# A transformer layer on eight cores: the transfers of the last head pair and the order of the weight chunks

## The edit

w_out is loaded in four pieces and the six x tiles one by one from SyncE, at set places of the last pair's order, instead of from GpSimd. The chunk's places become four; the fourth lies where an x tile lies during LN1, so chunk 6 waits for the end of LN1, and later loads run four chunks ahead instead of three. LN1 does four chunks instead of three, the projection seven instead of eight after its first. VectorE's passes of chunk i alternate with those of chunk i + 2. The exponential's bias is an immediate. The second half of w_v and the second pair's q and k weights are loaded after the guard of chunk 1 instead of after the eighth x tile. The order of the gate rows changes, and chunk 52 waits for the q and k units of the pair before last.

```diff
-JOBS += [("g", 128 * r, 0, 1024, 1024 * r) for r in range(16)]
+JOBS += [("g", 128 * r, 0, 1024, 1024 * r)
+         for r in (8, 9, *range(8), *range(10, 16))]
-W_ATT, W_PAIR = 3, 7
+W_ATT, W_PAIR = 4, 7
+XB = [i % 3 if i < 6 else (i + 1) % 4 for i in range(NW)]
...
@@ SyncE @@
             def w_load(i):
                 m, r0, c, F, _ = JOBS[i]
-                if i >= 3:
-                    sp.wait_ge(w_sub, i - 2)
-                sp.dma_start(out=qx[i % 3].ap()[:, 0:F],
+                if i == 6:
+                    sp.wait_ge(act_xl, NT)
+                elif i >= 3:
+                    sp.wait_ge(w_sub, i - 2 if i < 6 else i - 3)
+                sp.dma_start(out=qx[XB[i]].ap()[:, 0:F],
...
             def w_slot(i):
-                if i + 3 < NW:
+                if i <= 3:
                     w_load(i + 3)
+                if 3 <= i < NW - 4:
+                    w_load(i + 4)
...
+                if i == 52:
+                    sp.wait_ge(pe_unit, UNIT_N["qk", NP - 2, 1, 3] + 1)
...
+            def load_wo(j):
+                sl = slice(2048 * j, 2048 * j + 2048)
+                if j == 0:
+                    sp.wait_ge(pe_unit, LAST_QK + 1)
+                    sp.wait_ge(l_wocast, 64)
+                sp.dma_start(
+                    out=wo.ap().rearrange("p c n -> p (c n)")[:, sl],
+                    in_=wo_d[:, sl]).then_inc(l_wo, 16)
+
+            def load_xt(i):
+                sp.dma_start(out=x_t[i][:], in_=x_v[:, ORDER[i], :]
+                             ).then_inc(l_xt[i], 16)
...
+                if t == NT + 1:
+                    w_slot(3)
...
                 if last:
                     scatter(p - 1)
+                    load_wo(0)
                 w_slot(w0 + 2)
                 if last:
                     spread(p - 1, 2 * p - 2)
+                    load_wo(1)
...
                 if last:
                     spread(p - 1, 2 * p - 1)
+                    load_wo(2)
+                    load_xt(0)
                 w_slot(w0 + 4)
                 if last:
                     block_scatter(0)
                     block_spread(0)
+                    load_wo(3)
+                    load_xt(1)
...
                     block_scatter(1)
                     block_spread(1)
+                    load_xt(2)
                 w_slot(w0 + 6)
...
             block_scatter(2)
             block_spread(2)
+            load_xt(3)
             w_slot(W_OUTP)
+            for b in range(4 * NP - 3, 4 * NP):
+                sp.wait_ge(l_den[b % 3], 64 * (b // 3 + 1))
+            load_xt(4)
+            load_xt(5)
             sp.wait_ge(pe_block, 4 * NP)
...
@@ ScalarE @@
-                    AFT.Exp, bias=nb12.ap(), scale=0.125
+                    AFT.Exp, bias=-12.0, scale=0.125
...
@@ VectorE @@
             def w_part(i, part):
 
+                more = i + 2 < NW
                 if part == 0:
                     w_add_(i)
+                    if more:
+                        w_reduce(i + 2)
+                elif part == 1:
                     w_sub_(i)
-                elif part == 1:
-                    if i + 2 < NW:
-                        w_reduce(i + 2)
+                    if more:
+                        w_recip(i + 2)
+                else:
                     w_out_(i)
-                elif i + 2 < NW:
-                    w_recip(i + 2)
-                    w_mul_(i + 2)
+                    if more:
+                        w_mul_(i + 2)
...
-            for t in range(-4, NT + 1):
+            for t in range(-4, NT + 4):
...
-                if t in (9, 13):
+                if t in (9, 13, 17):
                     rope0((t - 9) // 4)
...
@@ GpSimd @@
-            g.wait_ge(l_x[7], 16)
-            load_wv(1)
-            load_wqk(1)
             for i in range(W_ATT + 2):
                 w_guard_(i)
+                if i == 1:
+                    load_wv(1)
+                    load_wqk(1)
...
-                    if j == 0 and p == NP - 1:
-                        g.wait_ge(pe_unit, LAST_QK + 1)
-                        g.wait_ge(l_wocast, 64)
-                        g.dma_start(
-                            out=wo.ap().rearrange("p c n -> p (c n)"),
-                            in_=wo_d).then_inc(l_wo, 16)
-                    if 1 <= j <= 4 and p == NP - 1:
-                        load_xt(j - 1)
```

More of the change, by code:

```diff
@@ L63 @@
 MM_STEP = {0: 3, 128: 2, 256: 1, 384: 1}
+XB = [i % 3 if i < 6 else (i + 1) % 4 for i in range(NW)]
+XB_N = [16 * sum(1 for j in range(i + 1) if XB[j] == XB[i])
+        for i in range(NW)]
 def off_diag(qb, kc):
@@ L192, in build_nc @@
     l_rb = sems("l_rb", 2)
-    l_wx = sems("l_wx", 3)
+    l_wx = sems("l_wx", 4)
     l_wt = sems("l_wt", 2)
@@ L257, in build_nc @@
     bqk = misc("bqks", [128, 2 * NP], F32, 64)
-    nb12 = misc("nb12", [128, 1], F32, 4)
     st6 = misc("st6", [128, 2, 2, 6], F32, 96)
@@ L305, in build_nc @@
               for i in range(4)]
-    qx = [at(f"qx{i}", OFF_Q + 16384 + 4096 * i, [128, 1024], F32)
-          for i in range(3)]
+    qx = [at(f"qx{i}", OFF_Q + 16384 + 4096 * i if i < 3 else
+             OFF_Q + 12288, [128, 1024], F32) for i in range(4)]
     qy = [at(f"qy{i}", OFF_Q + 28672 + 4096 * i, [128, 1024], F32)
@@ L385, in w_load @@
                 m, r0, c, F, _ = JOBS[i]
-                if i >= 3:
-                    sp.wait_ge(w_sub, i - 2)
-                sp.dma_start(out=qx[i % 3].ap()[:, 0:F],
+                if i == 6:
[3 more added lines that the diff above has]
+                sp.dma_start(out=qx[XB[i]].ap()[:, 0:F],
                              in_=w_src[m][r0:r0 + 128, c:c + F]
-                             ).then_inc(l_wx[i % 3], 16)
+                             ).then_inc(l_wx[XB[i]], 16)
             def w_store(i):
@@ L752, in out_proj @@
                 if i == 0:
-                    te.wait_ge(l_wo, 16)
+                    te.wait_ge(l_wo, 64)
                 if i in (0, 4, 8):
@@ L878, in w_abs_ @@
                 c.wait_ge(w_mul, i + 1)
-                c.activation(qy[i % 2][:, 0:F], qx[i % 3][:, 0:F], AFT.Abs,
+                c.activation(qy[i % 2][:, 0:F], qx[XB[i]][:, 0:F], AFT.Abs,
                              scale=2.0 ** 22).then_inc(w_abs, 1)
@@ L1013, in _ @@
                                  ).then_inc(act_rstd1, 1)
-                if t in (6, 8, 11, 14):
-                    w_abs_((6, 8, 11, 14).index(t))
+                if t in (6, 8, 11, 14, 17):
+                    w_abs_((6, 8, 11, 14, 17).index(t))
             c.wait_ge(dve_const, 1)
@@ L1085, in w_reduce @@
                 F = JOBS[i][3]
-                v.wait_ge(l_wx[i % 3], 16 * (i // 3 + 1))
-                v.tensor_reduce(qs_bm[i % 4][:, 0:F // 16], blk(qx[i % 3], F),
+                v.wait_ge(l_wx[XB[i]], XB_N[i])
+                v.tensor_reduce(qs_bm[i % 4][:, 0:F // 16], blk(qx[XB[i]], F),
                                 AX.X, Alu.max, apply_absolute_value=True
@@ L1099, in w_mul_ @@
                 v.wait_ge(w_rcp, i + 1)
-                v.tensor_tensor(blk(qx[i % 3], F), blk(qx[i % 3], F),
+                v.tensor_tensor(blk(qx[XB[i]], F), blk(qx[XB[i]], F),
                                 bc16(qs_bm[i % 4], F), Alu.mult
@@ L1105, in w_add_ @@
                 F = JOBS[i][3]
-                u, y = qx[i % 3][:, 0:F], qy[i % 2][:, 0:F]
+                u, y = qx[XB[i]][:, 0:F], qy[i % 2][:, 0:F]
                 v.wait_ge(w_abs, i + 1)
@@ L1351, in residual2 @@
                                 Alu.add).then_inc(dve_y, 1)
-            v.memset(nb12[:], -12.0)
             v.memset(ones32[:], 1.0)
@@ L1377, in _ @@
                 last = p == NP - 1
-                if p == 0:
-                    rope0(2)
                 w_slot(w0)
@@ L1494, in load_wqk @@
                     in_=wqk_h[p]).then_inc(l_wqk[p % 2], 16)
-            def load_xt(i):
-                g.dma_start(out=x_t[i][:], in_=x_v[:, ORDER[i], :]
-                            ).then_inc(l_xt[i], 16)
             def x_guard_(t):
@@ L1531, in _ @@
                                     ).then_inc(l_wocast, 16)
-                    if j == 0 and p == NP - 1:
-                        g.wait_ge(pe_unit, LAST_QK + 1)
-                        g.wait_ge(l_wocast, 64)
-                        g.dma_start(
-                            out=wo.ap().rearrange("p c n -> p (c n)"),
-                            in_=wo_d).then_inc(l_wo, 16)
-                    if 1 <= j <= 4 and p == NP - 1:
-                        load_xt(j - 1)
[L1541 to L1546, removed]
+            for i in range(W_OUTP + 2, NW):
                 w_guard_(i)
```

## What the kernel has to compute

```python
x = x + attn(layernorm(x), Wq, bq, Wk, bk, Wv, bv, Wo, bo)   # x: 8 x 2048 x 1024, 16 heads of 64
x = x + ffn(layernorm(x), w_gate, w_up, w_down)              # hidden width 2816
# attn: rotary embedding on q and k, causal softmax(q k / 8) v, then @ Wo + bo

def fp4_quant_dequant(x):              # blocks of 16 along the last dim
    scale = max(max|x of the block| / 6, 1e-12)
    q = nearest of [0, .5, 1, 1.5, 2, 3, 4, 6] to |x / scale|
    return q * sign(x) * scale

def fp4_linear(x, w):
    return fp4_quant_dequant(x) @ fp4_quant_dequant(w).T

def ffn(x):
    h = silu(fp4_linear(x, w_gate)) * fp4_linear(x, w_up)
    return fp4_linear(h, w_down)
```

## Baseline

| | |
|---|---|
| time, median of 3 runs | 1206.13 us (1202.55 to 1214.04) |
| profiled execution, its own time | 1216.7 us |
| its span in the trace (slowest core, 6) | 1215.1 us |
| busy: TensorE, VectorE, ScalarE, GpSimd | 1065.7, 995.3, 720.3, 151.6 us |
| w_out, one transfer of 2048 KB, issue to landing | 31.0 us, issued at 531.6 us |
| x tiles on GpSimd's queue, 512 KB each, median | 12.8 us |
| chunk loads of 512 KB, 520 to 660 us, median | 7.7 us |
| one VectorE pass over a chunk | 1.18 to 1.19 us |
| projection matmuls, first and last start | 616.3 and 732.3 us |

### Profiler output for the unedited kernel

One profiled execution on the slowest core, in us unless ns is written; L12 is line 12 of the kernel. 1 busy time (PEld: TensorE's weight loads), 2 busy tenths in 40 slices (PEclk: granted clock), 3 DMA queues, 4 the chain that ended last, 5 costly groups with the idle time before them and its releaser, 6 DMA issues.

```text
span 1215.1 us, 17349 instructions; the slowest of 8 cores (1186.5 to 1215.1 us)
## 1 busy us (share of the span) xinstructions
PE 1065.7 (88%) x5640; PEld 420.0 (35%) x5640; DVE 995.3 (82%) x967; ACT 720.3 (59%) x920; POOL 151.6 (12%) x145
## 2 busy tenths in 40 slices
PE   1889999999999989882686768899999999999996
PEld 0343333333332222220122213444444444444442
DVE  4498888778888899973675775999999999999974
ACT  3577989898889887982632355434444444444430
POOL 1011111101111111111110000111111111111110
PEclk9999999999999897965687879999999999999998
DMA  9946686869788774689976684123333322233322
GB/s 207 253 101 162 139 152 151 145 154 154 186 155 186 130 165 106 150 107 131 145 184 185 192 264 140 33 68 68 68 80 68 67 68 68 67 68 76 86 54 58
DMA packets 185192, 153.14 MB, mean 126 GB/s; under 512 B 152848, under 2 KB 156944, under 8 KB 184336
## 3 DMA queue, kind: packets, MB, share of 16 engines
q1 hardware_dynamic: 177024, 126.86, 47.2%
q0 software_dynamic: 4912, 13.64, 7.7%
q10 hardware_dynamic: 3168, 11.54, 2.8%
HBM read 94.98 MB, written 25.82 MB: 99 GB/s over the span
## 4 chain that ended last, share of the span: by engine, by line
PE 50%; DMA 16%; DVE 14%; issue 11%; SPq 3%; ACT 3%; POOL 2%; DVEq 0%; ACTq 0%; POOLq 0%
PE ps L790 12%; PE ps L801 12%; PE ps L819 11%; PE ps L680 4%; PE ps L669 3%; DMA dn<-den 3%; DVE qx L1108 3%; DMA stg<-qq 3%; DMA rscr<-rn 3%; DVE qs_bm L1087 2%; PE ps L700 2%; PE ps L733 2%; POOL qs_bmc L1481 2%; DMA rb<-rscr 2%; DMA qx<-wd 2%
## 5 line engine op out<-in xcount | busy, mean ns | idle before, releaser
L902 ACT ACTIVATE PT<-ps,nb 128x1024 bf16<-128x1024 f32 (+1 forms) x320 | 307.4, 1003 | 40.8 <-PE ps L707 30.8
L790 PE MATMUL ps<-wgT,xqT 128*128 128x512 bf16 (+1 forms) x768 | 170.8, 366 | 8.1 <-DMA xqT<-xqb 7.4
L700 PE MATMUL ps<-qk 64*128 64x512 bf16 (+3 forms) x640 | 123.9, 381 | 57.3 <-ACT PT L902 56.1
L801 PE MATMUL ps<-wuT,xqT 128*128 128x512 bf16 (+1 forms) x768 | 167.8, 361 | 0.0
L819 PE MATMUL ps<-wdT,hqT 128*128 128x512 bf16 x704 | 160.2, 384 | 6.5 <-DMA hqT<-hqb 6.5
L1481 POOL TENSOR_SCALAR qs_bmc<-qs_bm 128x64 f32<-128x64 f32 (+1 forms) x68 | 80.9, 1190 | 578.5 <-DVE qs_bm L1087 578.5
L680 PE MATMUL ps<-xlT,wqk 128*128 128x512 bf16 x512 | 145.5, 385 | 0.0
L733 PE MATMUL ps<-PT,vat 128*64 128x512 bf16 (+3 forms) x640 | 129.1, 400 | 0.9 <-ACT vat L912 0.6
L978 ACT ACTIVATE h_u<-ps,rstd 128x512 f32<-128x512 f32 (+1 forms) x96 | 62.3, 649 | 103.2 <-PE ps L790 103.2
L982 ACT ACTIVATE h_y<-ps,rstd 128x512 f32<-128x512 f32 (+1 forms) x96 | 62.5, 651 | 77.8 <-PE ps L801 77.6
L766 PE MATMUL ps<-wo_b,vat 128*128 128x512 bf16 x256 | 75.0, 445 | 37.4 <-DVE x_t L1246 31.9
(11 more groups left out here) (92 smaller groups left out, 1313.7 us busy)
## 6 DMA issues: line engine op xcount, KB each, us to landing
qx<-wu SPq DMA_DIRECT2D x22, 512.0 KB, 4.2
qx<-wg SPq DMA_DIRECT2D x22, 512.0 KB, 5.4
x_a<-x SPq DMA_DIRECT2D x16, 512.0 KB, 20.2
qx<-wd SPq DMA_DIRECT2D x16, 512.0 KB, 4.5
out<-x_t SPq DMA_DIRECT2D x16, 512.0 KB, 2.8
sw<-qk SPq DMA_DIRECT2D x56, 128.0 KB, 2.4
rb<-rscr SPq DMA_DIRECT2D x28, 256.0 KB, 4.7
xscr<-x_t ACTq DMA_DIRECT2D x12, 512.0 KB, 3.7
```

The lines of the kernel that those rows point to most:

```text
L700: mm = te.matmul(ps[:, 512 * h + o:512 * h + 512], q[sl, 1, kc * 128:(kc + 1) * 128], q[sl, 0, qb * 512 + o:(qb + 1) * 512], start=True, s ...
L790: mm = te.matmul(g_bank[k][:, 0:cn], xqT[t % 2].ap()[:, kc, :], wgT.ap()[:, n0:n1, kc, :], start=(kc == 0), stop=(kc == KC - 1))
L801: mm = te.matmul(u_bank[k][:, 0:cn], xqT[t % 2].ap()[:, kc, :], wuT.ap()[:, n0:n1, kc, :], start=(kc == 0), stop=(kc == KC - 1))
L902: c.activation(PT[n % NPT].ap()[:, :, o:512], PS[n % 2].ap().rearrange("p (h f) -> p h f", h=2)[:, :, o:512], AFT.Exp, bias=nb12.ap(), sca ...
```

## A guess before measuring

The prediction took TensorE to wait for DMA in the last pair, and the projection for VectorE's residual. Sum: 1206 - 18 (last pair) - 10 (projection) - 5 (LN1) = 1173 us, range 1150 to 1197.

## Timing with the edit

Run time went down by 4.0%.

The changed kernel is faster: the ratio of its time to that of the kernel before is 0.960, 95% interval 0.954 to 0.965. Its undisturbed runs took 1156.9 to 1162.3 us, against a median of 1208.4 us before. Two further runs of 1243.2 and 1261.9 us, in which one die ran at a lower clock, are left out of the ratio. The profiled execution took 1156.9 us, its slowest core (1) 1155.4 us.

The account below looks back on a forecast made before the run.

Parts of the forecast that it names:

- The last pair, forecast 18 us by the queue: Last head pair: w_out and x moved off GpSimd's queue leave nothing of 31 us beside a gather; 18 of 20 us back.
- Pairs 4 to 6, forecast nothing: Head pairs 4 to 6 in attention: the prediction counted no gain there.
- The projection, forecast 10 us: Behind attention: chunk moved to LN1 saves 6 us; with a fourth place and alternated passes, 10 us expected.
- The scatter behind the 1.5 MB load, forecast to stay: Scatter queued behind a 1.5 MB load: its 15.79 us in the chain of waits was to stay.
- LN1, forecast 5 us by the later w_v: In LN1 the first weight tile, 23.81 us before, lands sooner because w_v's second half starts later: 5 us.
- The immediate bias, forecast nothing: The exponential's bias as an immediate: claimed to be worth nothing.

## Review

### Why the direction was right and the main term was the wrong one

**The main cause of the measured gain is the alternated order of VectorE's passes.** Put alone into the kernel before, it gives a ratio of 0.974, and taken out of the changed kernel it costs 2.3% (0.983 against 0.960), while the whole change gives 0.960. The prediction named this part only as an extra in the output projection. Of the 31 us that it gives alone, 10.5 lie in pairs 4 to 6, 14.8 in the last pair and 5.3 behind the last exponential. How it works is shown for pairs 4 to 6; for the last pair it stays open.

The way is seen in VectorE's own row. The next two fences are timelines of VectorE in the last pair (start us, duration us, line, operation), the first of the kernel before on core 7, from one reduce to the next, the second of the changed kernel on core 1:

```profile
525.51 1.21 DVE L1087 TENSOR_REDUCE qs_bm<-qx 128x64 f32<-128x1024 f32 x1
526.64 1.22 DVE L1123 SCALAR_TENSOR_TENSOR qq<-qy,qs_bmc 128x1024 bf16<-128x1024 f32 x1
528.24 0.55 DVE L1094 RECIPROCAL qs_bm<-qs_bmc 128x64 f32<-128x64 f32 x1 [0.39 <-POOL qs_bmc L1481]
528.89 1.22 DVE L1100 TENSOR_TENSOR qx<-qx,qs_bm 128x1024 f32<-128x1024 f32 x1
530.04 1.22 DVE L1108 SCALAR_TENSOR_TENSOR qx<-qy,qx 128x1024 f32<-128x1024 f32 x1
531.36 1.23 DVE L1115 SCALAR_TENSOR_TENSOR qy<-qy,qx 128x1024 f32<-128x1024 f32 x1
532.50 1.21 DVE L1087 TENSOR_REDUCE qs_bm<-qx 128x64 f32<-128x1024 f32 x1
```

```profile
508.60 1.21 DVE L1125 TENSOR_REDUCE qs_bm<-qx 128x64 f32<-128x1024 f32 x1
509.73 1.22 DVE L1153 SCALAR_TENSOR_TENSOR qy<-qy,qx 128x1024 f32<-128x1024 f32 x1
511.33 0.55 DVE L1132 RECIPROCAL qs_bm<-qs_bmc 128x64 f32<-128x64 f32 x1 [0.39 <-POOL qs_bmc L1519]
511.80 1.16 DVE L1161 SCALAR_TENSOR_TENSOR qq<-qy,qs_bmc 128x1024 bf16<-128x1024 f32 x1
512.88 1.21 DVE L1138 TENSOR_TENSOR qx<-qx,qs_bm 128x1024 f32<-128x1024 f32 x1
514.01 1.22 DVE L1146 SCALAR_TENSOR_TENSOR qx<-qy,qx 128x1024 f32<-128x1024 f32 x1
515.14 1.21 DVE L1125 TENSOR_REDUCE qs_bm<-qx 128x64 f32<-128x1024 f32 x1
```

A pass that doesn't need its neighbour starts 1.13 to 1.15 us after it (1.08 behind the output pass, as at 512.88); the second rounding pass, which needs the result of the first, starts 1.32 us after it (530.04 to 531.36). The multiply that needs the reciprocal starts 0.65 us after it, an unrelated pass 0.47 us after it. Alternating two chunks puts an unrelated pass between each such pair: a chunk takes 6.54 instead of 6.99 us, with the same passes. In pairs 4 to 6 the shortest distances from reduce to reduce are the same two numbers. Seven chunks make 3.15 us a pair, and with the order alone pairs 4 to 6 became 3.2, 4.3 and 3.0 us shorter. The Trainium skill, page "VectorE: DVE Perf Modes", section "The DRAIN you can't avoid", says of a row of eight copies that a semaphore after each costs nothing extra. If that held for these passes too, the order would change nothing; in this trace a pass that waits for the one ahead starts 0.19 us later than one that doesn't, and the measurement decides.

That these small gaps reach the end shows that VectorE paces pairs 4 to 6. There the value projection is done and TensorE and ScalarE could finish a pair in 55.6 us, as the changed kernel does; with the old order, and the short exponential left in, the three took 181.3 us again instead of 168.2. The chain of waits fits this. Around pair 5 it ran through VectorE's passes, and from them to a transpose and a gather on SyncE, in the kernel before (core 6; start us, us, what):

```profile
406.94 1.15 DVE qx L1108
...
417.44 1.23 DVE qq L1123
...
418.74 1.25 SPq L412
...
420.14 9.46 DMA dn<-den
```

In the changed kernel (core 1) it runs through TensorE's matmuls and ScalarE's exponentials there:

```profile
392.42 0.75 PE ps L718 x3
...
395.12 0.84 ACT PT L940
```

Where VectorE is late, TensorE's clock is also lower: granted, as a mean of the levels of 2.4 GHz (1.00) and 1.2 GHz (0.50), the medians of the cores for pairs 4, 5 and 6 were 0.91 to 0.94 before, the same with the old order put back, and 0.97 to 1.00 after the change. How much of the lost time is the clock and how much the waiting no run separates. In pairs 1 to 3 TensorE has more to do (the value projection ends with pair 3, and TensorE is busy for 97% of them), and nothing moved by more than 1.1 us in all.

Point by point:

- *The last pair, forecast 18 us by the queue.* It shortened by 15.5 us, and the transfers alone, moved to SyncE's queue in the kernel before, took it from 71.6 to 56.3 us and the ratio to 0.989. But the alternated order alone does the same (56.8 us), and with the transfers put back on GpSimd's queue the changed kernel is as fast as with them moved (0.9615 against 0.960). So the term is right for the kernel before and is worth nothing on top of the rest: two parts of the change heal one stall, and the sum had given it to one of them. The size had also been read from the slowest core, where w_out took 31.0 us; on the other cores it took 11.7 to 26.6 us, though the last pair was long there too (61.2 to 76.0 us).
- *Pairs 4 to 6, forecast nothing.* This is the step that failed: the prediction put "the alternated passes" into the projection's 10 us alone. They gave most of the 14.7 us that these pairs gained: 10.5 when put alone into the kernel before, 13.1 lost when taken out of the changed one. VectorE's busy 55.87 of 62 us around pair 5 (core 6), and the chain of waits above, stood in the trace before.
- *The projection, forecast 10 us.* 13.9 us measured, of which 10.7 are left after the last exponential. The alternated order alone gives 5.3 us, and taking it out costs 1.9; the chunk moved out of the projection, the fourth place and the new order of the gate rows were not run one by one. And in time the moved chunk falls into pair 0: by the first exponential VectorE has started six reduces in both kernels, and pair 0 then holds eight instead of seven. It takes 60.5 us with the alternated order, but 68.2 without.
- *The scatter behind the 1.5 MB load, forecast to stay.* It did: in the changed kernel its spread is still issued 11 us after the end of its own issue (583.5 to 594.3 us), against 15 before. But what it held up has gone: before, the next chunk's load stood behind it in SyncE's order (issued at 642.9 us), and VectorE waited 10.3 us for that tile; after, no core waits for a tile in the projection.
- *LN1, forecast 5 us by the later w_v.* Undoing that load order alone cost 5.1 us there, of 7.4 us gained, and the first weight tiles took 21.8 to 25.4 us again on core 6 instead of 17.8 to 19.3 (23.8 to 27.1 before); the mechanism and the size were right. The order of the passes accounts for about 0.9 of the rest.
- *The immediate bias, forecast nothing.* Each exponential is 92 ns shorter (1137 to 1045 ns), and with the tile back the ratio is 0.964 against 0.960, intervals overlapping, the last exponential 2.6 us later. The Trainium skill, page "ScalarE: Activation LUTs", section "What ACT_TABLE_LOAD costs", gives about 93 ns for such an operand; the trace agrees. What it gives depends on the rest: in the old order pairs 4 to 6 were 1.6 us shorter with the immediate (and the other parts) than before the change; in the alternated order they grew by 4.7 us when the tile came back, and the last pair shrank by 3.0. Alone in the kernel before it was not run.

The forecast of 33 us (1173 us) against 49 measured (1208.4 times 0.040) is thus a right direction by a sum whose largest term was shared with a part it had hardly counted. That the time fell within the range of 1150 to 1197 us is in part luck: the last pair shortened about as forecast though either of two parts does it, and the 14.7 us of pairs 4 to 6 were not in the sum. Left open: why the alternated order alone also shortened the last pair. VectorE's waits there for the gather and the spreads fell from 19.1 to 3.5 us (means of the cores) with it, and the load of w_out landed in 8.9 to 11.5 us instead of 11.7 to 31.0, but no run changed that load's time by itself.

### What to carry to other kernels

Before a stage's gain is given to one part of a change, ask what else in the change touches the same wait: here either of two parts removed one stall, and only undoing and adding each alone told which was needed. An engine that is busy for most of a stage (VectorE for 85 to 92% of pairs 4 to 6 before, medians of the cores), in order, with a chain of small dependent passes, is a candidate for the pace even where the profile's page puts most waits elsewhere; placing an unrelated pass between two dependent ones adds no work and takes the gap away. A wait that can be seen is not always the one to remove first: with three places VectorE waited for tiles on every core (3.3 to 18.6 us in the kernel before); with four places and the old order it waited on none, and pairs 4 to 6 still took 181.3 us against 182.9 before.

### What the runs showed of the hardware that was not expected

- A VectorE pass of 128 x 1024 that waits for the pass just before it starts 1.32 us after it, an independent one 1.13 to 1.14 us (medians of the eight cores in pairs 4 to 6): about 0.19 us for the dependence alone.
- The same 2 MB load on the software queue took 11.7 to 31.0 us on the eight cores of one execution before, and 8.9 to 11.5 us with nothing changed but the order of VectorE's passes. On core 6, the slowest, the gather of 2 KB pieces beside it took 29.41 us.
- The bias operand of the exponential costs 92 ns at 1024 columns (1137 and 1045 ns), and with the tile back it was 1136 ns.
